# Six small shift operations of every chunk on VectorE instead of GpSimd in a graph attention kernel

**Profile.** How to read it: one execution, slowest core, us unless ns; L and a number is a source line. 1 busy time by engine, 2 the same in 40 slices (tenths; PEclk the granted TensorE clock), 3 DMA queues, 4 the chain that set the end, 5 groups by cost and what they waited for, 6 DMA issues and landing times. The chain is left out here.

```text
span 1094.6 us, 17210 instructions
## 1 busy us (share of the span) xinstructions
PE 1030.1 (94%) x5731; PEld 347.0 (32%) x5794; DVE 860.5 (79%) x1951; ACT 1023.3 (93%) x859; POOL 860.4 (79%) x712
## 2 busy tenths in 40 slices
PE   6899999999999999999999999999999999999985
PEld 3222333333333333333333333333333333333221
DVE  5987778787788787887788877878778877787895
ACT  1189999999999999999999999999999999999996
POOL 6565887987878878889779888798787887886762
PEclk9899999999999999999999999999999999999998
DMA  7992752737545466536636375273764545630300
GB/s 182 229 282 50 211 127 60 187 69 202 148 77 156 97 168 158 133 99 126 174 115 175 67 197 144 60 187 70 201 148 78 156 89 161 156 74 8 63 16 10
DMA packets 216745, 139.83 MB, mean 128 GB/s; under 512 B 197360, under 2 KB 198512, under 8 KB 216656
## 3 DMA queue, kind: packets, MB, share of 16 engines
q1 hardware_dynamic: 214176, 137.54, 51.2%
q10 hardware_dynamic: 2480, 1.19, 0.6%
HBM read 78.28 MB, written 3.07 MB: 74 GB/s over the span
## 5 line engine op out<-in xcount | busy, mean ns | idle before, releaser
L474 POOL TENSOR_TENSOR exps<-exps,mask_t 128x1024 f32<-128x1024 f32 (+3 forms) x238 | 499.3, 2102 | 156.1 <-ACT exps L637 150.3
L637 ACT ACTIVATE exps<-scores 128x1024 f32<-128x1024 f32 (+1 forms) x561 | 546.8, 1040 | 30.2 <-PE scores L1038 22.9
L594 ACT ACTIVATE exps<-exps 128x2048 f32<-128x2048 f32 (+3 forms) x288 | 549.9, 1910 | 4.4 <-POOL exps L474 3.3
L670 DVE CUSTOM_DVE_ANT_0 masked_out<-turn,mask 128x1024 bf16<-128x1024 f32 (+1 forms) x368 | 450.0, 1223 | 119.9 <-PE turn L918 110.4
L1035 PE MATMUL scores<-q_stack,k_stack 108*128 108x512 bf16 (+4 forms) x1152 | 389.8, 375 | 9.3 <-ACT exps L637 2.8
L918 PE MATMUL turn<-k_stack,q_stack 96*128 96x512 bf16 (+1 forms) x1128 | 356.6, 379 | 20.7 <-DVE halves L670 12.6
L948 PE MATMUL attended<-exps,values 128*32 128x512 f32 (+3 forms) x2304 | 304.7, 594 | 1.7 <-ACT exps L594 1.7
L679 DVE CUSTOM_DVE_ANT_0 masked_out<-turn,mask 128x476 bf16<-128x476 f32 (+1 forms) x368 | 239.3, 650 | 33.4 <-PE turn L918 28.0
L1030 PE MATMUL scores<-mask_t,eye_b 128*128 128x512 bf16 (+3 forms) x583 | 218.6, 375 | 6.3 <-ACT exps L637 5.3
L918 PEld LDWEIGHTS turn<-k_stack,q_stack 96*128 96x128 bf16 (+1 forms) x1128 | 96.0, 99 | 295.3 <-DVE halves L670 106.5
L1035 PEld LDWEIGHTS scores<-q_stack,k_stack 108*128 108x128 bf16 (+2 forms) x1152 | 106.0, 100 | 163.6 <-ACT exps L637 69.7
(11 more groups left out here) (99 smaller groups left out, 407.9 us busy)
## 6 DMA issues: line engine op xcount, KB each, us to landing
adj_in<-in_adj_dram SPq DMA_DIRECT2D x88, 750.0 KB, 5.5
q_stack<-part SPq DMA_DIRECT2D x192, 46.9 KB, 2.1
k_stack<-part SPq DMA_DIRECT2D x170, 46.9 KB, 2.1
adj_in<-in_adj_dram SPq DMA_DIRECT2D x8, 468.8 KB
x_in<-in_x_dram SPq DMA_DIRECT2D x8, 352.0 KB
residual<-in_x_dram SPq DMA_DIRECT2D x16, 128.0 KB
out_dram<-normed SPq DMA_DIRECT2D x16, 128.0 KB
mask_t<-mask SPq DMA_TRANSPOSE x96, 4.2
```

Of the source, the lines that this page charges most:

```text
L474: gp.tensor_tensor(exps[m, g % EXPS, :, 0:n], exps[m, g % EXPS, :, 0:n], mask_t[m, k % 2, mt, 0:n].rearrange("m (a n) -> m a n", a=1).to_b ...
L594: act.activation(both, both, ACT.Exp, scale=SCALE).then_inc(probs_ready, 1)
L637: act.activation(exps[m, g % EXPS, :, 0:width(k)], scores[m, g % 2, :, 0:width(k)], ACT.Prelu, alpha=SLOPE).then_inc(leaky_by_act, 1)
L670: ve.tensor_tensor_reduce(out=masked_out[n, 0, 0:2 * CHUNK], in0=wide[n, :, :].rearrange("n b m -> n (b m)"), in1=mask[n, k % 2, t, 0:2 * ...
```

**Old kernel.**

- median of 3: 1097.0 us (1095.87 to 1097.83)
- profiled execution: 1096.33 us, span 1094.6 us
- busy: TensorE, VectorE, ScalarE, GpSimd: 1030.1, 860.5, 1023.3, 860.4 us
- granted TensorE clock, mean: 0.993

**Reference program.**

```python
def reference(x, adj, kernel, attention_kernel, attention_kernel_2, bias):   # x 8x1500x64, adj 8x1500x1500, 0/1
    feats = einsum('bnf,hfo->bhno', x, kernel)
    f_self = einsum('bnf,hfd->hbnd', x, attention_kernel)
    f_other = einsum('bnf,hfd->hbdn', x, attention_kernel_2)
    scores = einsum('hbnd,hbdm->hbnm', f_self, f_other)
    masked = leaky_relu(adj * scores, 0.2) / sqrt(16) + where(adj == 0, -1e9, 0)
    attn = softmax(masked, -1) * (adj != 0)
    y = relu(attn @ feats + bias)                     # heads side by side: 1500 x 64
    return layernorm(x + y)
```

**Patch.** GpSimd's `make_shift` is gone. VectorE gets a `make_shift(k)` with the six operations that it had only for the first chunk, and runs it directly behind `top_of_halves(k)`, ahead of its next row maximum. The two conversions to bf16 are copies instead of an add and a multiply. Two waits that protected the buffers of masks and maxima now wait for the shift of two chunks ago instead of the maximum.

```diff
--- before.py
+++ after.py
@@ -131,7 +131,6 @@
         part1_ready = sem("part1_ready")
         part2_ready = sem("part2_ready")
         part3_ready = sem("part3_ready")
-        first_shift_step = sem("first_shift_step")
         shift_step = sem("shift_step")
         shift_ready = sem("shift_ready")
         scores_full = sem("scores_full")
@@ -198,7 +197,7 @@
 
         SLOT, WIDE_TOP, NARROW_TOP = 12, 13, 7
         VE_WORK = {"x_t": 20, "q_k": 31, "values": 25}
-        VE_WORK_AT = {SUMS_AT: 7, FINISH_AT + 1: 10, SHIFTS_AT: 7, STATISTICS_AT: 12}
+        VE_WORK_AT = { SUMS_AT: 7, FINISH_AT + 1: 10, SHIFTS_AT: 7, STATISTICS_AT: 12}
         LEAKY_WORK = 26
         NARROW_HELD = (FINISH_AT, FINISH_AT + 1, SHIFTS_AT, SHIFTS_AT + 1)
         ENDS = {1: 26}
@@ -454,7 +453,7 @@
                 gp.wait_ge(consts_gp, 11 + p)
 
             MASK_AT = ((3, 5, 7, 9), (3, 5, 9, 11), (3, 7, 11, 16))
-            RESIDUAL_AT, NORM_AT, SHIFT_AT, SPLIT_AT = 13, 23, 17, 11
+            RESIDUAL_AT, NORM_AT, SPLIT_AT = 13, 23, 11
 
             def make_mask(k, t):
                 n = CT * k + t
@@ -463,7 +462,7 @@
                 if k >= 2:
 
                     gp.wait_ge(mask_turned[k % 2], 16 * CT * (k // 2))
-                    gp.wait_ge(top_ready, k - 1)
+                    gp.wait_ge(shift_ready, k - 1)
                 gp.tensor_scalar(mask[0:rows, k % 2, t, 0:N], adj_in[0:rows, n % ADJS, :], -1.0, MASKED,
                                  ALU.add, ALU.mult).then_inc(mask_ready, 1)
 
@@ -485,29 +484,6 @@
                 gp.tensor_scalar(part2[:, :], rest[:, :], 0.0, 1.0, ALU.add, ALU.mult).then_inc(part2_ready, 1)
                 gp.wait_ge(part2_ready, g + 2)
                 gp.tensor_tensor(part3[:, :], rest[:, :], part2[:, :], ALU.subtract).then_inc(part3_ready, 1)
-
-            def make_shift(k):
-                def done(m):
-                    gp.wait_ge(shift_step, 5 * (k - 1) + m)
-
-                def parts(m):
-                    return shift_parts[:, :, 0:3 * HEADS].rearrange("p t (h m) -> p t h m", m=3)[:, :, :, m]
-
-                gp.wait_ge(top_ready, k + 1)
-                gp.tensor_scalar(clipped[:, :, :], top[:, k % 2], HIGH, LOW, ALU.min, ALU.max
-                                 ).then_inc(shift_step, 1)
-                done(1)
-                gp.tensor_tensor(minus_shift[:, :, :], clipped[:, :, :], top[:, k % 2],
-                                 ALU.subtract).then_inc(shift_step, 1)
-                done(2)
-                gp.tensor_scalar(parts(0), minus_shift[:, :, :], 0.0, 1.0, ALU.add, ALU.mult).then_inc(shift_step, 1)
-                done(3)
-                gp.tensor_tensor(shift_rest[:, :, :], minus_shift[:, :, :], parts(0),
-                                 ALU.subtract).then_inc(shift_step, 1)
-                done(4)
-                gp.tensor_scalar(parts(1), shift_rest[:, :, :], 0.0, 1.0, ALU.add, ALU.mult).then_inc(shift_step, 1)
-                done(5)
-                gp.tensor_tensor(parts(2), shift_rest[:, :, :], parts(1), ALU.subtract).then_inc(shift_ready, 1)
 
             def add_residual(k):
                 if k == 0:
@@ -567,8 +543,6 @@
                         add_residual(k - 1)
                     if u == NORM_AT and k > 0:
                         norm(k - 1)
-                    if u == SHIFT_AT and k + 1 < CHUNKS:
-                        make_shift(k + 1)
                     if u == SPLIT_AT and k % CPG == 0 and 2 <= k // CPG + 1 < GRAPHS:
                         split(k // CPG + 1)
             last_rstd(CHUNKS - 1)
@@ -665,7 +639,7 @@
                 if h == 0:
                     ve.wait_ge(mask_ready, CT * k + t + 1)
                 if v == 0 and k >= 2:
-                    ve.wait_ge(top_ready, k - 1)
+                    ve.wait_ge(shift_ready, k - 1)
                 ve.wait_ge(wide_full, use_no["top_wide", (k, v)])
                 ve.tensor_tensor_reduce(
                     out=masked_out[n, 0, 0:2 * CHUNK], in0=wide[n, :, :].rearrange("n b m -> n (b m)"),
@@ -690,22 +664,27 @@
                 ve.tensor_reduce(top[:, k % 2], halves[:, k % 2].rearrange("p a t h -> p t h a"), mybir.AxisListType.X,
                                  ALU.max).then_inc(top_ready, 1)
 
-            def first_shift():
+            def make_shift(k):
+                def done(m):
+                    ve.wait_ge(shift_step, 5 * k + m)
+
                 def parts(m):
                     return shift_parts[:, :, 0:3 * HEADS].rearrange("p t (h m) -> p t h m", m=3)[:, :, :, m]
 
-                ve.tensor_scalar(clipped[:, :, :], top[:, 0], HIGH, LOW, ALU.min, ALU.max).then_inc(top_ready, 1)
-                ve.wait_ge(top_ready, 1)
-                ve.tensor_tensor(minus_shift[:, :, :], clipped[:, :, :], top[:, 0], ALU.subtract
-                                 ).then_inc(first_shift_step, 1)
-                ve.wait_ge(first_shift_step, 1)
-                ve.tensor_copy(parts(0), minus_shift[:, :, :]).then_inc(first_shift_step, 1)
-                ve.wait_ge(first_shift_step, 2)
+                if k > 0:
+                    ve.wait_ge(top_ready, k)
+                ve.tensor_scalar(clipped[:, :, :], top[:, k % 2], HIGH, LOW, ALU.min, ALU.max).then_inc(shift_step, 1)
+                done(1)
+                ve.tensor_tensor(minus_shift[:, :, :], clipped[:, :, :], top[:, k % 2], ALU.subtract
+                                 ).then_inc(shift_step, 1)
+                done(2)
+                ve.tensor_copy(parts(0), minus_shift[:, :, :]).then_inc(shift_step, 1)
+                done(3)
                 ve.tensor_tensor(shift_rest[:, :, :], minus_shift[:, :, :], parts(0),
-                                 ALU.subtract).then_inc(first_shift_step, 1)
-                ve.wait_ge(first_shift_step, 3)
-                ve.tensor_copy(parts(1), shift_rest[:, :, :]).then_inc(first_shift_step, 1)
-                ve.wait_ge(first_shift_step, 4)
+                                 ALU.subtract).then_inc(shift_step, 1)
+                done(4)
+                ve.tensor_copy(parts(1), shift_rest[:, :, :]).then_inc(shift_step, 1)
+                done(5)
                 ve.tensor_tensor(parts(2), shift_rest[:, :, :], parts(1), ALU.subtract).then_inc(shift_ready, 1)
 
             def shift_to_rows(k):
@@ -824,7 +803,7 @@
             for e in range(CT * HEADS):
                 early_top(e)
             ve.wait_ge(early_read, CT * HEADS)
-            first_shift()
+            make_shift(0)
             shift_to_rows(0)
             for kind, arg in ahead_uses:
                 wide_top(*arg) if kind == "top_wide" else narrow_top(*arg)
@@ -844,6 +823,7 @@
                             narrow_top(*arg)
                             if arg[1] == CT * HEADS - 1:
                                 top_of_halves(arg[0])
+                                make_shift(arg[0])
                         elif s == slot and kind == "finish":
                             finish(arg)
                         elif s == slot and kind == "shifts":
```

**After the run.** Change in run time: +4.3%.

The kernel with the change took 1144.82 us (median of 4), the kernel before 1097.39 us beside it: a ratio of 1.0432, with a 95% interval from 1.0411 to 1.0452. It is 47.4 us slower, about 2 us for each of the 23 chunks. The forecast was 1105 us.

What follows compares the result with a forecast made beforehand. The prediction took ScalarE to set the time mid-run, busy 969.31 of 980 us. 23 chunks at 0.43 us are 10 us, less 2 us won: 8 us on 1097 us, for 1105 us, range 1096 to 1116 us.

Steps and rivals of the forecast that it cites:

- The direction and the path: VectorE's next row maximum, at 433.44 us, moves by about 1.0 us and can hold up TensorE's scores, then ScalarE; slower: chance 0.65.
- The size of the operations: VectorE's six shift operations take 1.3 us a chunk, from 1.47 us measured for the first chunk at 48.65 to 50.12 us.
- a first operation that may be shorter elsewhere: First of VectorE's six operations in the first chunk's shift: 0.38 of 1.47 us, the reason for taking 1.3 us.
- What would be hidden: Two score buffers and TensorE's waits elsewhere hide more than half of the 1.0 us; 0.43 us a chunk stays on the path.
- VectorE's 202 idle us: VectorE's idle time in the 980 us between 60 and 1040 us, by which the no-loss case lets it catch up.
- The gain on GpSimd: ScalarE's waits for GpSimd's masks, 3.3 us, shrink as GpSimd drops six operations in 23 chunks: 2 us won.
- 10 less 2: Loss of 10 us from 23 chunks at 0.43 us, less 2 us won from GpSimd: 8 us.
- The rival of the prediction: VectorE catches up inside the chunk, score buffers absorb the microsecond, GpSimd's relief leaves 1096 us; chances: faster 0.13, within 0.2% 0.22.

**Why the prediction was wrong.**

**The main cause.** The change put VectorE's six small operations between the maximum of both halves and the next row maximum, the one that gives TensorE its PSUM region back. TensorE issues in order, so the scores stood behind that region and ScalarE behind the scores. VectorE was held 2.09 us a chunk on average, not 1.3 us, because its operations waited for GpSimd's operation in flight. The longer waits of TensorE brought its clock down to half as well. TensorE's waits for VectorE's row maxima grew from 12.6 to 48.9 us, and the kernel lost 47.4 us where the forecast had 8. An unused copy of the six operations, with GpSimd's part left as it was, lost 47.3 us: it is all in what VectorE does there.

**The direction and the path were right.** The forecast said that the next row maximum would move and take the scores and ScalarE with it. ScalarE's waits for scores grew from 6.5 to 50.8 us. With the same operations behind the next wide row maximum instead of in front of it, the loss was 10.8 us. What failed is how much of the time was to be hidden, the length of the six operations and the clock.

**The size of the operations was wrong.** The forecast took the six operations at 1.3 us a chunk, from the first shift, the only one that VectorE makes in the kernel before. That is right only where no operation of GpSimd is in flight: the six take 1.27 us then, 2.09 us on average and up to 3.49 us. The sum of the stretching, 18.9 us, agrees with what the runs leave for it: six reductions that never wait, put in the same place of the kernel before and 1.3 us long, cost 17.7 us; the change with its clock mostly kept up, by five extra matmuls in TensorE's wait, cost 36.0 us: a difference of 18.3 us. The row of the first shift held the warning. Its first operation took 0.38 us where its like took 0.17 us, and ended at 49.03 us; GpSimd's masks of that time ended at 49.00 us:

```profile
42.99 6.01 POOL L467 TENSOR_SCALAR mask<-adj_in 128x1500 bf16<-128x1500 f32 x4
```

The forecast called it "a first operation that may be shorter elsewhere". It had met GpSimd's end and waited 0.2 us for it; in the middle of the run GpSimd is busy four fifths of the time, so longer meetings were to be expected there. The Trainium skill, "SBUF — State Buffer" (section "SBUF: two separate sides"), has the rule: GpSimd shares one port pair with those operations of VectorE that are in a 2-port mode or have two SBUF inputs (these only against a GpSimd operation that reads SBUF); whichever starts first has the pair for the whole instruction, and "the other fully blocks". The trace agrees, though it does not show the mode of an operation: `clipped`, the first difference and the cast were stretched to the end of GpSimd's operation in some chunks, by up to 1.1 us, and ended 0.02 to 0.05 us behind it, while the six reductions put in their place (186 to 193 ns in 138 cases) and the change's wide row maxima, which read PSUM (1214 to 1227 ns in 368 cases), never were.

**What would be hidden was wrong.** Of the 1.0 us by which the next row maximum was to move, the forecast let 0.43 us reach the path of a chunk; two score buffers and TensorE's waits elsewhere were to hide the rest. Six reductions of 1.3 us without any meeting cost 17.7 us, 0.77 us a chunk. The traces, chunk by chunk, show how little was hidden. Below, the delay is the time from the maximum of both halves to the next row maximum, less the same time in the kernel before; the loss is by how much a chunk grew, from one copy of the sums out of PSUM to the next. All are typical chunks of the first six graphs with the clock kept up; the position is that of the chunk in work:

| position of the chunk in its graph | six reductions: delay, loss | change: delay, loss | hidden |
|---|---|---|---|
| first | 0.90, 0.83 us | 1.58, 1.50 us (run with five extra matmuls in TensorE's wait) | 0.07 to 0.08 us |
| second | 0.89, 0.37 us | 1.39, 0.85 us | 0.5 us |
| third | 1.02, 0.88 us | 2.29, 2.15 us | 0.14 us |

In these chunks the hidden part is close to a constant, not a share: what slack there was, 0.07 to 0.5 us, is used up first, and from there each microsecond of VectorE's hold is one of the kernel's. It is not so everywhere. In the second position up to 0.7 us were hidden in some chunks, and in the last two chunks of the seventh graph and the first of the eighth 0.7 to 1.8 us: with the six reductions these three lost nothing, at a delay of 0.83 to 0.89 us. Why there is more slack near the end no run shows. VectorE's 202 idle us on average, and the two score buffers, said nothing about that place.

**The clock was left out.** Before, the granted clock was 1.00 from 60 to 1040 us. After the change it fell to 0.50 (1.2 of 2.4 GHz) eight times between 100 and 1085 us, each time in TensorE's wait for VectorE or within 0.8 us behind it, for about 3.4 or 7 us. The columns after the busy times are clock, DMA share and GB/s:

```profile
317.00:324.00 7.00, 5.94 (x23) 2.06 (x23) 4.20 (x10) 2.26 (x3) 0.00 (x0) 0.52 0.30 79
451.00:458.00 7.00, 4.42 (x31) 1.51 (x32) 6.22 (x17) 4.38 (x5) 2.20 (x2) 1.00 0.32 81
```

In both, TensorE waits equally long at the same step of its chunk:

```profile
318.06 1.04 PE L898 MATMUL turn<-k_stack,q_stack 96*128 96x512 bf16 x2 [2.52 <-DVE halves L644]
```

```profile
455.24 0.61 PE L898 MATMUL turn<-k_stack,q_stack 96*128 96x512 bf16 x2 [2.51 <-DVE halves L644]
```

The chunk of the first grew by 4.88 us, that of the second by 2.15 us: 2.7 us is the price of that low stretch. Priced in the same way, the six shorter stretches cost 1.3 to 1.7 us each, all eight about 15 us. With five extra matmuls in TensorE's wait only two low stretches were left in the middle and the loss fell from 47.4 to 36.0 us, so about 11 us were the clock's. This is less than 15 us mostly because one of the two that were left cost 1.7 us itself, and because the chunk behind a low stretch grew by up to 0.4 us less than its like. The Trainium skill, "TensorE: Matmul & The Clock Gate" (section "What's actually happening"), says that the default state is throttled and activity releases the throttle, watched in a window that runs freely; by that rule like waits may end at either clock, as they do here.

**The gain on GpSimd was wrong, but small.** The forecast gave 2 us back for the six operations that GpSimd no longer makes. With GpSimd's shift kept and an unused copy of the six on VectorE, the time was the same as with the change (ratios 1.0428 and 1.0432): no gain is seen.

**The sum.** 17.7 us for 1.3 us of work in that place, about 18 us for the waits for GpSimd, about 11 us for the clock: 47 us, where the forecast had 10 less 2. The three parts are differences between kernels that follow one on the other (the six reductions, the change with matmuls in the wait, the change), so that they add up to the loss is no proof; the second is borne out by the 18.9 us of stretching in the trace, the third by the low stretches that went. The first holds one low stretch of its own near the end, so each is good to a few us. In the profiled execution of the change 3.5 us more were lost before the first moved operation: the clock fell at 57.9 us, though TensorE had done the same as in the kernel before up to there. The profiled run with the unused copy shows no such fall, and nothing ties it to the change. Two more of the four executions of the change had the same mean clock of 0.971; the fourth had 0.976 and took 1142.26 us, so about 3 of the 47.4 us may be this fall.

**The rival of the prediction.** That VectorE would catch up in its idle time and nothing be lost was wrong in the same way: it did catch up at once (behind the delayed wide and narrow row maxima from 316.77 us on it idled 0.56 us again before the next, at 319.13 us, waiting for TensorE), but TensorE and ScalarE had waited 2.52 and 3.77 us by then.

**What to carry to other kernels.**

Before work moves to an engine with idle time, look at what it is put in front of. Ahead of an operation that returns a single buffer to the busy engines, each microsecond was one of the kernel's in most chunks here, once the few tenths of slack were used. Take durations for VectorE's operations on SBUF from places where GpSimd is as busy as in the place of the change, and read a small operation of unusual length as a wait, by comparing its end with the end of GpSimd's operation. Six operations put one release later cost 10.8 us instead of 47.4.

**What the hardware showed that was not expected.**

- A wait of VectorE for GpSimd is not listed as idle time: it lies in the operation's duration. A cast of 16 elements a lane took 185 to 1314 ns, `clipped` 174 to 1268 ns, and one chain of six can wait twice (3.49 us where it takes 1.27).
- TensorE waits of 2.51 and 2.52 us at the same step of two chunks ended once at full and once at half clock.
- Useless matmuls in a wait made the kernel 11 us faster (1.0326 against 1.0432), by keeping the clock up.
